# Output projections of three chunks in four blocks each instead of two halves

**Trace summary.** How to read it: one execution, slowest core, us unless ns; L and a number is a source line. 1 busy time by engine, 2 the same in 40 slices (tenths; PEclk the granted TensorE clock), 3 DMA queues, 4 the chain that set the end, 5 groups by cost and what they waited for, 6 DMA issues and landing times.

```text
span 417.4 us, 7494 instructions
## 1 busy us (share of the span) xinstructions
PE 377.6 (90%) x2866; PEld 151.6 (36%) x2866; DVE 277.4 (66%) x582; ACT 334.2 (80%) x428; POOL 138.5 (33%) x194
## 2 busy tenths in 40 slices
PE   5888877999999998989999899899899799999995
PEld 5566224223222321211222211212133466666664
DVE  5789998996234079994032999995423956666764
ACT  2486895997899889999998999999997466656570
POOL 5830475242220223041400702402003354555450
PEclk9999999999999999999999999999999999999999
DMA  7500011000460001138000102110000000101011
GB/s 171 158 2 0 3 52 52 1 2 0 102 127 26 2 0 39 39 82 147 0 27 2 50 27 75 40 63 2 27 2 25 0 2 2 52 2 51 2 51 55
DMA packets 27947, 16.26 MB, mean 39 GB/s; under 512 B 18561, under 2 KB 25348, under 8 KB 27908
## 3 DMA queue, kind: packets, MB, share of 16 engines
q1 hardware_dynamic: 27456, 15.47, 14.2%
q10 hardware_dynamic: 452, 0.28, 0.2%
HBM read 6.30 MB, written 2.10 MB: 20 GB/s over the span
## 4 chain that ended last, share of the span: by engine, by line
PE 38%; ACT 33%; issue 13%; DVE 9%; POOL 3%; SPq 2%; DMA 1%; ACTq 0%; DVEq 0%
ACT probs L633 32%; PE pp L1302 12%; PE pp L1245 8%; PE pp L1310 6%; PE pp L1224 5%; POOL probs L510 3%; PE pp L1155 3%; PE pp L1095 2%; DMA x<-in_L_attn_x_dram 1%; SPq L383 1%; DVE yden L875 1%; PE pp L1283 1%; PE pp L1265 1%; DVE stacks L1055 1%; PE pp L1123 0%
## 5 line engine op out<-in xcount | busy, mean ns | idle before, releaser
L633 ACT ACTIVATE probs<-pp 128x1024 f32<-128x1024 f32 x272 | 252.4, 1134 | 16.6 <-PE pp L1224 16.5
L1245 PE MATMUL pp<-probs,vst 128*32 128x512 f32 (+3 forms) x1280 | 146.3, 539 | 8.6 <-POOL probs L510 8.5
L510 POOL TENSOR_SCALAR_AFFINE_SELECT probs<-probs 128x256 f32<-128x256 f32 (+1 forms) x112 | 56.5, 522 | 217.3 <-ACT probs L633 215.4
L1224 PE MATMUL pp<-stacks 64*128 64x512 f16 (+3 forms) x640 | 97.7, 351 | 13.9 <-ACT probs L633 4.8
L1224 PEld LDWEIGHTS pp<-stacks 64*128 64x128 f16 x640 | 24.6, 93 | 135.5 <-ACT probs L633 114.1
L539 POOL TENSOR_TENSOR probs<-probs 128x512 f32<-128x512 f32 x27 | 40.9, 1513 | 37.2 <-ACT probs L656 37.2
L1302 PE MATMUL pp<-xh,qkv 128*128 128x512 f16 x128 | 48.5, 379 | 0.0
L1302 PE MATMUL pp<-xl,qkv 128*128 128x512 f16 x128 | 48.5, 379 | 0.0
L1245 PEld LDWEIGHTS pp<-probs,vst 128*32 128x32 f32 x1280 | 27.0, 108 | 54.8 <-issue 37.9
L647 ACT ACTIVATE probs<-pp 128x512 f32<-128x512 f32 x32 | 19.1, 597 | 33.7 <-PE pp L1302 33.5
L1050 DVE TENSOR_TENSOR probs<-probs,pp 128x512 f32<-128x512 f32 x32 | 21.9, 685 | 20.3 <-ACT probs L647 17.4
(11 more groups left out here) (154 smaller groups left out, 372.9 us busy)
## 6 DMA issues: line engine op xcount, KB each, us to landing
x<-in_L_attn_x_dram SPq DMA_DIRECT2D x4, 512.0 KB, 5.1
w<-in_L_ffn_w_gate_up_dram SPq DMA_DIRECT2D x8, 256.0 KB, 2.7
ynum<-yraw SPq DMA_DIRECT2D x16, 128.0 KB, 2.7
yden<-yraw SPq DMA_DIRECT2D x16, 128.0 KB, 2.9
out_dram<-x SPq DMA_DIRECT2D x3, 512.0 KB, 3.0
w<-in_L_ffn_w_proj_dram SPq DMA_DIRECT2D x4, 256.0 KB, 2.7
wqkv<-in_L_attn_Wq_dram SPq DMA_DIRECT2D x1, 256.0 KB, 4.3
wo<-in_L_attn_Wo_dram SPq DMA_DIRECT2D x1, 256.0 KB, 5.4
```

Of the source, the lines that this page charges most:

```text
L510: nc.gpsimd.affine_select(out=d, in_=d, compare_op=ALU.is_ge, fill=0.0, base=0, pattern=[[0, d.shape[1]], [1, BLK]], channel_multiplier=-1 ...
L633: nc.scalar.activation(probs_v[:, n % PRING, 2 * p:2 * p + 2, :], pair(SLOT[("S", n, p)])[:, :, :], ACT.Exp, scale=exp_scale).then_inc(pro ...
L1224: ins = mm(pair(SLOT[u])[:, j, col:col + CH - q0], kst[rows, i, BLK * s:BLK * (s + 1)], qst[rows, c % 2, RATIO // 2 * i + p, q0:CH], start ...
L1245: ins = mm(acc(i)[32 * r:32 * r + 32, q0:CH], vst[:, s, i, :], probs_v[:, n % PRING, bank, col:col + CH - q0], start=s == 0, stop=n == LAS ...
```

**Old kernel.**

| | before |
|---|---|
| time, median of 3 runs | 420.38 us (420.23 to 421.18) |
| the profiled execution: time / span | 419.13 / 417.4 us |
| TensorE busy | 377.6 us (90%) |
| ScalarE busy | 334.2 us (80%) |
| VectorE busy | 277.4 us (66%) |
| GpSimd busy | 138.5 us (33%) |
| L633, 272 exponentials: busy / idle before them | 252.4 / 16.6 us |
| L1155, the projections' 64 matmuls on TensorE: busy | 16.3 us |

**Computes.**

```python
xn = layernorm(x)
q, k, v = xn @ Wq + bq, xn @ Wk + bk, xn @ Wv + bv      # q and k normalised per head, then RoPE
attn = softmax(where(causal, q_r @ k_r.T / sqrt(hd), -inf))
y = (attn @ v).reshape(B, T, C)
attention = y @ Wo + bo                                  # the output projection
gate, up = split(xn @ ternary(w_gate_up).T)
ffn = rms_norm(silu(gate) * up) @ ternary(w_proj).T
return x + attention + ffn
```

**Change tried.** The projection of chunks 0, 1 and 2 is one block of 128 rows at a time, at four places of the next chunk. Semaphore counts go from two a chunk to four, VectorE adds 256 columns a time instead of 512, and what stood behind the second half on VectorE (`squares`, `rope_a`, `pieces`) stands behind the fourth block. The last chunk's projection is as before.

```diff
-O_STEP = [(14, 17), (7, 11), (6, 10)]
+O_STEP = [(14, 16, 18, 20), (5, 7, 9, 11), (6, 9, 12, 15)]
...
                     sp.wait_ge(acc_out, RATIO * c + i + 1)
                     if i == 0 and c:
-                        sp.wait_ge(o_psum, 2 * c)
+                        sp.wait_ge(o_psum, BPC * c)
...
                     elif e[0] == "O":
-                        _, c, half = e
+                        _, c, tb = e
                         dve.wait_ge(xbo_ready, c + 1)
-                        dve.wait_ge(o_psum, 2 * c + half + 1)
-                        b0 = BPC * c + 2 * half
-                        rows = x[:, b0:b0 + 2, :]
-                        nc.vector.tensor_tensor(rows, pair(SLOT[e])[:, 0, :].rearrange("p (n c) -> p n c", c=C), rows,
-                                                ALU.add).then_inc(o_out, 1)
-                        if half:
+                        dve.wait_ge(o_psum, BPC * c + tb + 1)
+                        row = x[:, BPC * c + tb, :]
+                        nc.vector.tensor_tensor(row, pair(SLOT[e])[:, 0, 0:C], row, ALU.add).then_inc(o_out, 1)
+                        if tb == BPC - 1:
                             if c == 1:
                                 squares(c + 2)
                                 rope_a(c + 2)
...
                     elif kind == "O":
-                        out_projection(e[1], pair(SLOT[e]), (2 * e[2], 2 * e[2] + 1))
+                        out_projection(e[1], pair(SLOT[e]), (e[2],))
```

More of the change, by code:

```diff
@@ L1039, in gate_and_finish @@
                     if n == O_TILE + 1:
-                        dve.wait_ge(o_psum, 2 * (NCH - 1) + 1)
+                        dve.wait_ge(o_psum, BPC * (NCH - 1) + 1)
                         rows = x[:, BPC * (NCH - 1):NBLK, :]
@@ L1317, in down @@
                         pe.wait_ge(acc_out, RATIO * NCH)
-                        pe.wait_ge(o_out, 2 * (NCH - 1) + 1)
+                        pe.wait_ge(o_out, BPC * (NCH - 1) + 1)
                     elif ht == 0:
```

**Effect.** New time over old: 1.0134, so slower.

| | before | changed |
|---|---|---|
| time, median | 420.31 us (419.07 to 421.18, 4 runs) | 425.95 us (424.06 to 427.09, 4 runs) |
| ratio, 95% interval | 1 | 1.0134 (1.0103 to 1.0165) |
| the profiled execution: time / span | 419.13 / 417.4 us | 426.12 / 424.4 us |

The change makes the kernel 1.3% slower, 5.6 us, where 0.5% was forecast. A later repeat, next to other runs, gave 426.75 us against 420.14, a ratio of 1.0165 (1.0130 to 1.0200).

A forecast was written before the change was run, and what follows sets the result against it. Exponentials on ScalarE were taken to set the pace between 60 and 317 us. The terms summed as 420.4 + 3.9 + 0.3 - 2.1 = 422.5 us; the stated prediction was 422.3 us, range 420.8 to 423.8.

The forecast's parts named there:

- a wait in the DMA queue: Chunk 1: copies of y wait for the block moved to step 20; transposes behind them land near 125.8 us, not 121.5.
- The length of the stop: Start of chunk 2: last block ends near 109.9 us, 4.2 us later; first exponential slips 3.9 us net of chunk 1's saving.
- costs 0.3 more: Chunk 2, two steps on: a QKV block met with less lead of TensorE over ScalarE adds 0.3 us.
- the saving, 2.5 us: Chunks 1, 2 and 3: blocks idle ScalarE less than halves, saving 0.4, 0.7 and 1.4 us, 2.5 us together.
- 0.96 us, half of what a half took: Each projection block keeps TensorE from scores 0.96 us, against 1.92 for a half; with full lead ScalarE idles under 0.1 us.
- the rest of chunk 2: Chunk 2: shorter idling of ScalarE with blocks gives back 0.7 us.
- chunk 3, to the last three rows of exponentials: Chunk 3: shorter idling of ScalarE with blocks gives back 1.4 us.
- The rival that the transposes land in time: Before chunk 2: no late transposes, the 2.5 us saving stands alone, 417.9 us; faster by over 0.2% had chance 0.11.

**Why the prediction was wrong.**

**The main cause of the measured outcome is the one that was named: a wait in the DMA queue.** The prediction said that moving the last projection block of chunk 0 from step 17 to step 20 of chunk 1 makes the copies of y, and the eight DMA transposes behind them in the same queue, go too late, and that TensorE, which needs what they write, then stands in front of chunk 2. With only the transposes put ahead of the copies in the queue, and all blocks as changed, the kernel took 419.53 us, 0.9981 of before, where the changed kernel took 425.95 us, 1.0134 of before. With the old halves and only that wait added, it took 425.66 us, a ratio of 1.0113. So the queue's delay is what costs, and the projections' new form isn't.

**One wait holds all that stands behind it.** In the changed kernel the transposes' data were complete at 104.84 us, but the copy of y ahead of them started at 111.91 us and they were issued from 114.33 us. "DMA: Bandwidth & Descriptors" in the Trainium skill, in its section "Anatomy of one DMA", says that DMA engines don't wait on semaphores; a wait is made on the issuing sequencer before anything is dispatched. The trace agrees with that: transfers whose own data were ready stood for 7.0 us behind a copy whose wait hadn't ended (104.84 to 111.81), and 2.5 us more while it and three other copies were issued.

**The length of the stop came out about right, in part by luck.** The forecast was that the last block ends near 109.9 us, that the transposes are 4.2 us later, and that the first exponential of chunk 2 slips by 3.9 us. The rows are those of a repeat of the changed kernel (profiled execution 424.70 us) whose clock was at full level all the way to this stop, as in the kernel before (419.13 us). There the block ends at 110.43 us and the copy starts at 110.52 instead of 105.76 us, 4.8 us later; the copies that follow took 0.55 us less to issue than before, so the last transpose is issued 4.2 us later (123.68 against 119.47). TensorE starts chunk 2 at 125.86 instead of 121.73 us, and the first exponential comes at 126.57 instead of 122.38, each 4.1 to 4.2 us later.

**The step that failed is the term "costs 0.3 more" for what follows the stop.** The prediction took it to be only the QKV block two steps on, met with less lead, that is with fewer scores formed ahead of ScalarE. From the first scores of chunk 2 to the copy of that QKV block the kernel before takes 6.85 us and the changed one 8.55, 1.7 us more. TensorE had idled 3.9 us, its granted clock had fallen from 1.00 to 0.50, the lower of its two levels (1.2 of 2.4 GHz), and for some 6 us four score matmuls took 1.04 us instead of 0.61. With dummy transposes on TensorE throughout the stop, the clock stayed at 1.00 and the stretch took 6.48 us. So the lower clock costs 2.1 us of it; without it the stretch is 0.4 us shorter than before, so "less lead" cost nothing that these rows show. In two other kernels with the same stop, the one with only the wait added and one with the stop filled for 3.49 us, the lower level lasted some 3 us and the stretch took 7.48 and 7.52 us: the price was 1.0 us. "TensorE: Matmul & The Clock Gate" in the Trainium skill, under "What's actually happening", says that the throttled state is the default and that activity releases it. The runs agree: the idle stop brought 0.50, and the stop that was filled throughout kept 1.00.

**The second term that was mis-sized is the saving, 2.5 us.** It was worked out as 0.4, 0.7 and 1.4 us for chunks 1, 2 and 3. With the transposes issued first, the stretch of chunk 1 from one QKV copy to the next took 47.17 us (81.63 to 128.80) against 46.82 before (81.76 to 128.58), a loss of 0.35. With halves kept for chunk 1 and blocks in chunks 2 and 3, chunk 2 gave 0.0 and chunk 3 gave 0.53; that kernel took 419.45 us, 0.9975 of before. A block kept TensorE from scores for 1.06 us (110.68 to 111.74) and not for 0.96 us, half of what a half took, as the forecast had it. And ScalarE, instead of one idle time of 1 to 2 us, has two or three, most of 0.2 to 0.7 us, and each restart of the exponentials adds 0.1 us that isn't shown as idle. That blocks two steps apart meet a lead that isn't refilled fits these rows, as only chunk 3, with three steps between blocks, gained; no run varied the spacing alone.

The sum as it should have stood, from the same repeat of the changed kernel, each term as the shift of a row against before:

| term | forecast, us | measured, us |
|---|---|---|
| start of chunk 2 (first exponential in the forecast, TensorE's scores in the measurement), net of chunk 1's saving | 3.9 | 4.13 |
| behind the stop, to the QKV copy | 0.3 | 1.70 |
| the rest of chunk 2 | -0.7 | 0.03 |
| chunk 3, to the last three rows of exponentials | -1.4 | -0.96 |
| together, attention | 2.1 | 4.90 |
| behind the attention, to the issue of the last copies to memory | 0 | 1.35 |
| the last copies to memory | 0 | -0.75 |
| the span (417.4 to 422.9 us) | 2.1 | 5.5 |

The measured 4.90 us is the shift of ScalarE's row at 305.86 us to 310.76. In chunk 3 this execution did better than the five others with the same blocks there, which gained 0.55 or 0.56 us. The 1.35 us behind the attention are a second fall of the clock, to about 0.5 between 336 and 340 us, which isn't the change's doing as far as the runs show (see the last section); the forecast had no term for it, nor for the last copies. The range, 420.8 to 423.8 us, left out the measured 425.95, because it allowed for the stop's length but for no price behind it. The forecast's last line, 422.3 us, was also 0.2 us below its own sum of 422.5. The rival that the transposes land in time didn't come true: TensorE's stop is there in every kernel that has the late wait, and gone in the one that issues the transposes first.

**What to carry to other kernels.**

Before a job is moved later, look for everything that waits for its last part, the DMA queues above all: a copy that has to wait may stand ahead of transfers that don't. Here the queue ran until 2.3 us before its data were needed, and putting the urgent transfers first turned a ratio of 1.0134 into 0.9981 (425.95 us into 419.53). When a change makes TensorE stand idle for some 4 us, add what the lower clock takes afterwards, here 1.0 to 2.1 us. And when a long job is cut up to hide it in an engine's lead, measure what one part takes and count the restarts and the steps between the parts: here four parts in place of two gained 0.5 to 1.0 us in one chunk of three and nothing in the other two.

**What was not expected of the hardware.**

The granted clock also falls where the change has no part. In the profiled execution of the changed kernel it was 0.72 between 70 and 76 us, and the QKV copy there came at 75.33 us, 1.5 us later against the rows in front of it than in the kernel before; the repeat of the same kernel was at 1.00 in that stretch and has its copy at 73.39. The kernel with the queue's wait alone showed the same 0.72, the one with the transposes first did not. TensorE idles in front of this stretch in every kernel, so some executions fall and others don't.

The same happens once more where the attention ends. TensorE idles 2.1 us between its last two half projections. These are ScalarE's first exponential behind them in the kernel before, whose clock was at 1.00, and in the repeat of the changed kernel, whose clock was at 0.64 and 0.51 in the two stretches from 336 to 340 us:

```profile
334.34 0.60 ACT L647 ACTIVATE probs<-pp 128x512 f32<-128x512 f32 x1 [4.76 <-PE pp L1302]
...
340.58 0.60 ACT L648 ACTIVATE probs<-pp 128x512 f32<-128x512 f32 x1 [6.12 <-PE pp L1301]
```

ScalarE idles 1.36 us more. Five of the eight profiled executions fell there, among them that of the kernel with the transposes first, which has no stop (6.45 us idle); of the three that did not, one has the change and the late wait (4.76 us idle). It is in the spread of the times: six runs of the changed kernel had mean clocks of 0.980 to 0.987, the two at 0.987 took 424.7 us and the two at 0.980 took 427.4 and 428.0; seven of the kernel before had 0.992 to 0.997, those at 0.997 took 419.1 to 420.1 us and the others 421.1 to 421.5. What decides it stays open, and so does whether the change makes these falls more frequent.

In the kernel whose stop was filled for 3.49 us only, TensorE then idled 1.84 us, and the clock fell to 0.50 for about 3 us, but only after the first scores, at 128 us.
